# Constant multiplies on TensorE in the setup and between the stages, and setup loads on two queues

**Profile.** One profiled execution on the slowest core, in us unless ns is written; L12 is line 12 of the kernel. 1 busy time (PEld: TensorE's weight loads), 2 busy tenths in 40 slices (PEclk: granted clock), 3 DMA queues, 4 the chain that ended last, 5 costly groups with the idle time before them and its releaser, 6 DMA issues.

```text
span 491.2 us, 10753 instructions
## 1 busy us (share of the span) xinstructions
PE 417.1 (85%) x3096; PEld 382.8 (78%) x3096; DVE 294.0 (60%) x718; ACT 246.1 (50%) x591; POOL 308.2 (63%) x266
## 2 busy tenths in 40 slices
PE   3999998989899881489998998999989999889960
PEld 3999988989899881478777887888878878778840
DVE  2434586979789797645554654655555565545640
ACT  2435453553545441345555665656646556546550
POOL 0246584856648556537667776767577676676772
PEclk9999999999899995599999999999999999989995
DMA  6577757484766722347977887878878888777785
GB/s 219 186 220 227 242 172 241 146 269 129 224 195 191 244 79 68 108 125 137 194 139 150 154 135 141 164 118 162 155 119 151 163 131 150 154 121 141 123 155 63
DMA packets 36688, 78.70 MB, mean 160 GB/s; under 512 B 9248, under 2 KB 9632, under 8 KB 36016
## 3 DMA queue, kind: packets, MB, share of 16 engines
q0 software_dynamic: 16512, 39.64, 44.3%
q1 hardware_dynamic: 20144, 38.67, 25.3%
HBM read 50.90 MB, written 35.78 MB: 176 GB/s over the span
## 4 chain that ended last, share of the span: by engine, by line
DMA 42%; issue 17%; DVE 12%; PE 10%; POOL 7%; ACT 6%; SPq 2%; POOLq 1%; ACTq 1%; DVEq 1%
DMA out<-y_out,scatter_ix 25%; DMA rows<-xc_rows,gather_ix 9%; DMA x_in<-in_xT 6%; ACT y_out L614 3%; PE ps_xc L983 3%; PE ps_rows L1099 2%; POOL norms L366 2%; POOL x_lo L359 2%; DVE inv_norm L684 2%; DVE logits L693 1%; POOL out L445 1%; DMA bias_col<-in_base_bT 1%; DVE logits L697 1%; DVE row_hot L758 1%; DVE xc L674 1%
## 5 line engine op out<-in xcount | busy, mean ns | idle before, releaser
L445 POOL DMA_INDIRECT out<-y_out,scatter_ix x70 | 112.1, 1601 | 56.6 <-issue 26.4
L437 POOL DMA_INDIRECT rows<-xc_rows,gather_ix x76 | 77.8, 1024 | 31.3 <-issue 19.8
L359 POOL TENSOR_TENSOR x_lo<-x_in,x_hi 128x512 fp32r<-128x512 f32 x32 | 44.0, 1378 | 65.1 <-ACT x_hi L499 65.1
L975 PE MATMUL ps_hid<-g_hi,w_hi 128*128 128x256 f32 x288 | 81.6, 283 | 2.2 <-DVE g_lo L924 2.2
L976 PE MATMUL ps_hid<-g_lo,w_hi 128*128 128x256 f32 x288 | 81.3, 282 | 0.0
L977 PE MATMUL ps_hid<-g_hi,w_lo 128*128 128x256 f32 x288 | 81.3, 282 | 0.0
L1099 PE MATMUL ps_rows<-ident,rows 128*128 128x128 f32 x296 | 45.6, 291 | 27.8 <-DMA rows<-xc_rows,gather_ix 27.7
L918 DVE COPY gate_table<-rows 128x8 f32 (+1 forms) x74 | 14.8, 203 | 86.8 <-DMA rows<-xc_rows,gather_ix 82.4
L1099 PEld LDWEIGHTS ps_rows<-ident,rows 128*128 128x128 f32 x296 | 32.8, 145 | 37.6 <-issue 31.5
L975 PE MATMUL ps_y<-w_hi,h_hi 128*128 128x512 f32 x144 | 60.4, 419 | 0.0
L924 DVE TENSOR_TENSOR g_lo<-ps_rows,g_hi 128x512 fp32r<-128x512 f32 x74 | 48.2, 687 | 18.7 <-ACT g_hi L600 18.4
(11 more groups left out here) (136 smaller groups left out, 909.1 us busy)
## 6 DMA issues: line engine op xcount, KB each, us to landing
x_in<-in_xT SPq DMA_DIRECT2D x32, 256.0 KB, 4.3
w_raw<-in_weights SPq DMA_DIRECT2D x16, 512.0 KB, 4.9
xc_rows<-xc SPq DMA_DIRECT2D x32, 256.0 KB, 2.3
out<-in_x SPq DMA_DIRECT2D x30, 256.0 KB, 3.9
b_sb<-in_b SPq DMA_DIRECT2D x8, 256.0 KB, 4.2
rows<-xc_rows,gather_ix POOLq DMA_INDIRECT x76, 4.3
out<-y_out,scatter_ix POOLq DMA_INDIRECT x70, 5.0
base_nat<-in_base_w SPq DMA_DIRECT2D x1, 1024.0 KB, 7.0
```

Source lines behind the costliest of these rows:

```text
L359: pool.tensor_tensor(x_lo[t // 2 % 2][:, t % 2, :, :], x_in[t % 2][:], x_hi[t // 2 % 2][:, t % 2, :, :].bitcast(F32), ALU.subtract).then_i ...
L437: pool.indirect_dma_start(rows[a][:], None, xc_rows, bass.IndirectOffsetOnAxis(ap=gather_ix[a][:, 0:1], axis=0))\
L445: pool.indirect_dma_start(out, bass.IndirectOffsetOnAxis(ap=ix[a][:, 0:1], axis=0), y[a][:], None, compute_op=ALU.add).then_inc(scattered[ ...
L975: pe.matmul(dst, sta[0], mov[0], start=start, stop=False)
```

**Starting point.**

| what | value |
|---|---|
| median of 3 runs | 492.79 us (491.7 to 493.23) |
| the profiled execution's own time | 493.05 us |
| span of the profile | 491.2 us |
| TensorE busy | 417.1 us, 85% |
| VectorE, ScalarE, GpSimd busy | 294.0, 246.1, 308.2 us |
| granted TensorE clock, 180 to 185 us | 1.00 of full speed |
| granted TensorE clock, 185 to 190 us | 0.61 |
| granted TensorE clock, 190 to 210 us | 0.50 |
| DMA busy share, 0 to 10 us and 10 to 20 us | 0.57 and 0.91 |

**Task.**

```python
def cond(x, w, W_base, b_base, As, Bs):          # SCALING = 2
    out = einsum('btc,oc->bto', x, W_base) + b_base
    h = einsum('btc,erc->bter', x, As)
    return out + einsum('bter,eor,be->bto', h, Bs, w) * SCALING

def ffn(x, w1, b1, w2, b2, centroids, w_route):
    logits = einsum('bsd,ed->bse', normed(x), normed(centroids)) \
           + einsum('bsd,ed->bse', x, w_route)
    gates = top_2_softmax(logits)
    h = gelu(einsum('bsd,edh->bseh', x, w1) + b1)
    return einsum('bse,bsed->bsd', gates, einsum('bseh,ehd->bsed', h, w2) + b2)

out = x + ffn(cond(x, cond_8, ...), ...)
```

**Change tried.** TensorE multiplies a tile of ones by itself, repeated over 512 columns, into the PSUM tile ps_lora: 8 times at the start, 4 times behind the transposes of the low-rank weights, 22 times behind the token stage, 14 times behind the lists of the last batch but one, and 18 times behind the first expert's list. The results are not read. Six of the setup's loads are issued by ScalarE; base_nat comes ahead of the low-rank weights, in two pieces, and base_sb in four pieces, each with its own semaphore. The low-rank B product of the router moves behind the base weights' products, and the copies and splits on VectorE and ScalarE follow that order.

```diff
--- before.py
+++ after.py
@@ -165,8 +165,9 @@
         lora_in = sem("lora_in")
         cond_in = sem("cond_in")
         small_in = sem("small_in")
-        base_in = sem("base_in")
+        base_in = [sem(f"base_in{k}") for k in range(4)]
         bias_in = sem("bias_in")
+        bias_col_in = sem("bias_col_in")
         b1_in = sem("b1_in")
         router_in = sem("router_in")
         nat_in = sem("nat_in")
@@ -298,12 +299,10 @@
             load(router[E:E2, :], w_route, router_in)
             load(ident[:], consts[:, IDENT:IDENT + P], router_in)
             load(cond_sb[:, 0:B], cond, cond_in)
+            load(base_nat[:, 0:2, :], base_w[:, 0:2 * D].rearrange(chunks, k=2), base_nat_in)
             load(a_raw[:], lora_a, a_in)
-            load(b_nat[:], lora_bT.rearrange(chunks, k=KC), nat_in)
-            load(base_nat[:], base_w.rearrange(chunks, k=KC), base_nat_in)
-            load(bias_col[:], base_bT, base_nat_in)
-            load(x_in[0][:], x_tile(0), x_loaded[0])
-            load(base_sb[:, :, 0:D], base_wT.rearrange(chunks, k=KC), base_in)
+            for k in range(2):
+                load(base_sb[:, k, 0:D], base_wT[:, k * D:(k + 1) * D], base_in[k])
             load(x_in[1][:], x_tile(1), x_loaded[1])
             load(b_sb[:, 0:D], lora_b, lora_in)
             load(bias[:, 0:D], base_b.partition_broadcast(P), bias_in)
@@ -486,6 +485,13 @@
         @block.scalar
         def _(act):
 
+            act.dma_start(base_nat[:, 2:4, :], base_w[:, 2 * D:4 * D].rearrange("p (k o) -> p k o", k=2)).then_inc(base_nat_in, 16)
+            act.dma_start(b_nat[:], lora_bT.rearrange("p (k o) -> p k o", k=KC)).then_inc(nat_in, 16)
+            act.dma_start(x_in[0][:], xT[0:P, :].rearrange("p (k t) -> p k t", k=KC)).then_inc(x_loaded[0], 16)
+            for k in range(2, 4):
+                act.dma_start(base_sb[:, k, 0:D], base_wT[:, k * D:(k + 1) * D]).then_inc(base_in[k], 16)
+            act.dma_start(bias_col[:], base_bT).then_inc(bias_col_in, 16)
+
             act.wait_ge(setup_step, 1)
             act.activation(c_norm[:, 1:2], c_norm[:, 0:1], ACT.Sqrt).then_inc(c_sum, 1)
             act.wait_ge(router_in, ROUTER)
@@ -539,13 +545,14 @@
             act.wait_ge(a_turned, 1)
             act.activation(a_hi[:].rearrange("p k r -> p (k r)"), ps_xc[0][:, 0, :], ACT.Copy).then_inc(a_hi_done, 1)
             x_high(0, 0)
-            x_high(1, 1)
             for k in range(KC):
-                act.wait_ge(router_kept, 3 + k)
+                act.wait_ge(router_kept, 2 + k)
                 act.activation(base_hi[:, k, :], base_sb[:, k, :], ACT.Copy).then_inc(base_hi_done, 1)
-                if k == 1:
-                    act.wait_ge(lora_in, 16)
-                    act.activation(b_hi[:], b_sb[:], ACT.Copy).then_inc(b_hi_done, 1)
+                if k == 0:
+                    x_high(1, 1)
+            act.wait_ge(lora_in, 16)
+            act.wait_ge(router_kept, 2 + KC)
+            act.activation(b_hi[:], b_sb[:], ACT.Copy).then_inc(b_hi_done, 1)
             act.wait_ge(setup_step, 9)
             lora_high(0, 0, 0)
             x_high(2, 2)
@@ -789,25 +796,24 @@
             vec.wait_ge(a_hi_done, 1)
             vec.tensor_tensor(a_lo[:].rearrange("p k r -> p (k r)"), ps_xc[0][:, 0, :],
                               a_hi[:].rearrange("p k r -> p (k r)").bitcast(F32), ALU.subtract).then_inc(a_lo_done, 1)
-            vec.wait_ge(router_made, 2)
-            vec.tensor_copy(b_sb[:, D:WIDE], ps_xc[0][:, 1, 0:E2]).then_inc(router_kept, 1)
-            vec.wait_ge(base_nat_in, BASE_NAT)
-            step(vec.tensor_copy(bias_nat[:], bias_col[:].unsqueeze(2).to_broadcast([P, KC, P])))
-
             def base_low(k):
                 vec.wait_ge(base_hi_done, k + 1)
                 vec.tensor_tensor(base_lo[:, k, :], base_sb[:, k, :], base_hi[:, k, :].bitcast(F32), ALU.subtract)\
                     .then_inc(base_lo_done, 1)
 
-            vec.wait_ge(base_in, 16)
             for k in range(KC):
-                vec.wait_ge(router_made, 3 + k)
+                vec.wait_ge(router_made, 2 + k)
+                vec.wait_ge(base_in[k], 16)
                 vec.tensor_copy(base_sb[:, k, D:WIDE], router_base_at(k)).then_inc(router_kept, 1)
                 if k:
                     base_low(k - 1)
+            vec.wait_ge(router_made, 2 + KC)
+            vec.tensor_copy(b_sb[:, D:WIDE], ps_xc[0][:, 1, 0:E2]).then_inc(router_kept, 1)
+            vec.wait_ge(bias_col_in, 16)
+            step(vec.tensor_copy(bias_nat[:], bias_col[:].unsqueeze(2).to_broadcast([P, KC, P])))
+            base_low(KC - 1)
             vec.wait_ge(b_hi_done, 1)
             vec.tensor_tensor(b_lo[:], b_sb[:], b_hi[:].bitcast(F32), ALU.subtract).then_inc(b_lo_done, 1)
-            base_low(KC - 1)
             lora_low(0, 0, 0)
             vec.wait_ge(router_made, 3 + KC)
             vec.tensor_copy(bias[:, D:WIDE], ps_xc[1][:, 0, 0:E2]).then_inc(router_kept, 1)
@@ -1030,6 +1036,14 @@
                                          start=(t == 0), stop=(t == TB - 1))
                 last.then_inc(listed, 1)
 
+            def keep_warm(count):
+
+                for i in range(count):
+                    pe.matmul(ps_lora[:].rearrange("p (r c) -> p r c", r=D // P), ones[:], ones[:].unsqueeze(1).to_broadcast([P, D // P, P]),
+                              start=True, stop=True)
+
+            pe.wait_ge(setup_step, 4)
+            keep_warm(8)
             pe.wait_ge(setup_step, 12)
             turned = ps_list[:, 0:2, :].rearrange("p a c -> p (a c)")
             for k in range(KC):
@@ -1040,11 +1054,8 @@
             for k in range(KC):
                 last = pe.transpose(ps_xc[0][:, 0, k * P:(k + 1) * P], a_raw[:, k * P:(k + 1) * P], ident[:])
             last.then_inc(a_turned, 1)
+            keep_warm(4)
             pe.wait_ge(router_kept, 1)
-            pe.wait_ge(nat_in, 16)
-            for k in range(KC):
-                last = pe.matmul(ps_xc[0][:, 1, 0:E2], b_nat[:, k, :], routerT[:, k, :], start=(k == 0), stop=(k == KC - 1))
-            last.then_inc(router_made, 1)
             pe.wait_ge(base_nat_in, BASE_NAT)
 
             def base_rows(c):
@@ -1055,8 +1066,12 @@
 
             for c in range(KC):
                 base_rows(c)
+            pe.wait_ge(nat_in, 16)
+            for k in range(KC):
+                last = pe.matmul(ps_xc[0][:, 1, 0:E2], b_nat[:, k, :], routerT[:, k, :], start=(k == 0), stop=(k == KC - 1))
+            last.then_inc(router_made, 1)
             pe.wait_ge(setup_step, 13)
-            pe.wait_ge(router_kept, 3)
+            pe.wait_ge(router_kept, 2)
             for k in range(KC):
                 last = pe.matmul(ps_xc[1][:, 0, 0:E2], bias_nat[:, k, :], routerT[:, k, :], start=(k == 0), stop=(k == KC - 1))
             last.then_inc(router_made, 1)
@@ -1067,7 +1082,7 @@
                 for t in range(TB):
                     n = b * TB + t
                     if t == 0 and not before:
-                        pe.wait_ge(router_kept, 2)
+                        pe.wait_ge(router_kept, 2 + KC)
                     if t == 1 and not before:
                         pe.wait_ge(router_kept, 3 + KC)
                     linear(n, b, t, t == 0 and not before and isinstance(n, int) and n == 0)
@@ -1081,14 +1096,18 @@
                         rank_tokens(b - 1)
 
             over_batches(pe, batch)
+            pe.wait_ge(lora_lo_done, 2 * B)
+            keep_warm(22)
             rank_tokens(B - 1)
             make_lists(B - 2)
+            keep_warm(14)
 
             pe.wait_ge(first_hots, 3)
             pe.wait_ge(list_summed, B)
             for t in range(TB):
                 last = pe.matmul(ps_list[:, 0, :], row_hot[:, t, 0, :], col_hot[:, t, 0, :], start=(t == 0), stop=(t == TB - 1))
             last.then_inc(first_listed, 1)
+            keep_warm(18)
             pe.wait_ge(list_summed, B + 1)
 
             def turn_rows(g, a):
```

**Estimate beforehand.** The prediction took the setup to be bound by TensorE's wait for base_nat and bias_col and by the lower clock, with TensorE idling between the stages. Sum: 492.8 - 3 (setup) - 1.3 (between stages) = 488.5 us, range 485 to 492.4.

**After the run.** The kernel now needs 0.80% more time.

| | before | after |
|---|---|---|
| median | 492.25 us (4 runs, 490.01 to 493.23) | 496.47 us (4 runs, 493.93 to 498.64) |
| ratio after / before | | 1.0080, 95% interval 1.0041 to 1.0118 |
| the profiled execution's own time | 493.05 us | 493.93 us |
| span of the profile | 491.2 us | 492.1 us |
| TensorE busy | 417.1 us | 431.9 us |

The change makes the kernel slower by 0.8%. The profiled execution of the changed kernel is the shortest of its four, so its span understates the loss; where the loss arises is read from the starts in the table. The first linear output is 2.53 us late, and the lag has grown to 3.68 us when the linear layer ends. Medians in this document are over all executions, while ratios and their intervals use the executions in the fast state alone, so a ratio need not be the quotient of two medians.

The account below looks back on a forecast made before the run.

Parts of the forecast that it names:

- the lead of the setup: Setup, before the first linear output: earlier base_nat and the clock holding for part of the products gain 3 us.
- base_nat lands near 8 us: Setup: base_nat, loaded first on two queues, lands near 8 us instead of a wait until 10.80; its products start near 9.5.
- The router's delay: Setup: ScalarE issues six loads ahead of its square root, delaying the router by 1.5 us.
- The B product's cost: Setup: the b_nat product, 1.73 us before the wait for base_nat, now stands behind base_nat's products and gives back some gain.
- the clock would hold for part of the products: Setup, TensorE's products and adapters: the full clock holds for part of them, 3 us gained.
- The lower clock throughout: Setup: if all 48 products and the adapters run at the low clock, the linear part begins 2 us later.
- The 1.3 us forecast between the stages: Token to expert stage: faster up matmuls free the transposes 2.1 us sooner; VectorE's list limits the gain to 1.3 us.
- a lead is carried on: Linear part: the next x tiles are loaded behind the first output, so the setup's lead, 3 us, is carried on.
- The way to the other side: Multiplies fail to raise the setup clock, router and added products cost 2 us, stage change under 1: 494 us; slower 0.09.

**Why the prediction missed: the lead of the setup was a lag.**

The main cause of the measured 0.8% is that the setup's chain, from the first loads to the first linear output, has become longer instead of shorter: VectorE's first output comes at 28.84 us instead of 26.31. Two parts of the change lengthen it, and either one is enough for that: the order, in which the router's product with the low-rank B (the B product) moved behind its products with the base weights (the base products, which read base_nat), and the loads on two queues. The order is shown to cost time: put alone into the kernel before, with no load and no multiply changed, it took 497.31 us against 493.45 (ratio 1.0060, interval 1.0023 to 1.0097), with the first output at 29.69 us. The loads are shown to lengthen the setup: with them and the multiplies, but the old order, the first output came at 31.07 us; what that costs in time stayed open (491.47 us beside 487.23, without an interval).

The two do not add. Before, the B product ran while TensorE waited for base_nat, and cost nothing. Moved behind the base products it costs 1.5 to 1.7 us, and bias_nat, an operand of the next product that VectorE makes only behind it, another 0.6. With the new loads A, the low-rank weights whose transposes stand ahead of the base products on TensorE, lands at about 11.4 us, after base_nat, so the wait is gone and the B product is on the chain in either place, as are the four constant multiplies behind A's transposes (1.71 us). The loads and the order together, without multiplies, gave a first output at 30.49 us, near the 29.69 of the order alone.

Point by point:

- **That base_nat lands near 8 us, and the base products start near 9.5: this step failed.** They started at 14.11 us, 4.6 us later than that. The slower half of base_nat landed at 10.6 us, no earlier than the whole of it before (about 10.4). And the sum left out A: its load went from 2.7 to 8.5 us, to 11.45 us, behind half of base_nat on its own queue and beside the bulk of the other. On the path stood the load that had not been asked after.
- **The router's delay, put at 1.5 us, was 3.3** (its transposes at 8.75 instead of 5.41 us), but it was not on the path, as A came later. It was sized by ScalarE's issuing, and for that alone it was near: ScalarE was done with its loads and first square root at 5.18 us, 1.7 us behind the 3.45 us at which it squared the router's rows before. The rest is late landings: of the router's rows and the identity, and last of cond_sb, 4 KB that VectorE scales ahead of the router and that landed 5.7 us after its issue instead of 1.7. These loads ran beside ScalarE's. The Trainium skill ("DMA: Bandwidth & Descriptors", Issuing engines are not separate DMA queues) says that DMAs of several issuing engines run on the same 16 engines and interleave, so that a second issuer saves only issue time; the 5.7 us of cond_sb, which kept its place in its own queue, and the unmoved landing of base_nat agree.
- **The B product's cost, taken from its row, held**: 1.48 us in the changed kernel, 1.72 where the order was put alone. The 0.6 us for bias_nat behind it were missed.
- **That the clock would hold for part of the products held in the changed kernel's profile**: base and B products took 5.27 us where at the lower clock they take 8.5 (five at 1.71), 3.3 us less where 3 were forecast. But it is no property of the kernel, and so in part luck: in three of the five profiles with the multiplies these products ran at the lower clock throughout, in one of them with the same loads and the same multiplies at nearly the same times.
- **The lower clock throughout, said to make the linear part 2 us late, does not follow from a start at 9.5 us.** From there six groups of eight products at 1.71 us and 2.7 us of adapters would end at 22.5 us, by this estimate 0.4 us behind the 22.06 us of before.
- **The 1.3 us forecast between the stages were 0.8 in the changed kernel's profile** (28.03 us from the last linear matmul to the expert stage's third gather, 28.79 before), **and no gain is shown**: that stretch took 28.03 to 29.28 us in the five profiles with the multiplies and 27.04 to 29.80 in the three without. The mis-sized term is the up product, the expert's first: its 24 matmuls were to go from 0.21 to 0.12 us each and save 2.1 us, and it took 4.46 us instead of 4.81. The clock fell three matmuls into it, when the last constant multiply lay over 5 us back and TensorE had done little since, and rose again for the last five; before, the last five already did, so not all 24 had something to give.
- **That a lead is carried on held for the lags, but not for a small lead**: in the changed kernel the lag is 2.53 us at the first output, 3.68 at the last linear matmul, 2.92 at the third gather. In the five other profiles with a lag the third gather was late by the lag of the first output to within 1.2 us; with the multiplies alone a lead of 0.72 us had become a lag of 0.42. Beyond the third gather one profile does not tell: from there to the end the spans of the kernels before and after are 279.8 and 277.8 us, and in the six other kernels, with the same expert stage, they are 272.1 to 287.8. The ratio over the runs agrees with the 2.92 us, which are 0.6% of the time.

The way to the other side that the prediction named, a delayed router and added products for 2 us, named the added products rightly, but made the loss hang on the multiplies failing to raise the clock. In the changed kernel's one profiled execution they raised it, and the lag was there all the same; that execution is the shortest of its four, and what the clock did in the other three is not shown. Without any multiplies the same loads and order took 497.60 us against 493.14 (ratio 1.0069, interval 1.0031 to 1.0107), so the loss does not need them. Alone the multiplies took 491.44 us against 493.14, ratio 0.9957 with an interval that ends at 0.9997.

**What to carry to other kernels.**

Before loads are moved to a second queue, list for each the engine that waits and what stands ahead of that wait in program order: a small load is delayed by bulk on the other queue (cond_sb, 1.7 to 5.7 us), and it is the last load on the chain that sets the start. A was delayed more, but it was also moved behind half of base_nat on its own queue, and the runs do not tell the two apart. A product that sits in a wait is free only there; moved behind the thing waited for, it costs its whole duration and that of whatever follows it on the other engines. The constant multiplies between the stages ended 5 us before the work that they were for, and most of that work ran at the lower clock in all five profiles; whether multiplies closer to it would help was not tried.

**What the runs showed of the hardware.**

- Two DMA queues do not move the bulk faster: about 400 GB/s was reached before as after, and 0.5 MB on one queue took 4.3 to 4.5 us when it was issued first, 7.8 to 8.8 us when megabytes of the other queue ran beside it. The Trainium skill ("DMA: Bandwidth & Descriptors", Queues, rings and completion order) says that each DMA engine goes round robin between its queues by packets; the trace shows landings as that would give, not the packets.
- A load of 4 KB, the fourth on SyncE's queue and issued at 1.93 to 1.95 us in every kernel, landed 5.6 to 5.7 us after its issue in the three profiles in which ScalarE's bulk loads were issued from 0.74 us on, and 1.6 to 1.7 us after it in the five others.
- The same eight constant multiplies, from 1.44 us on and 3.59 us long, were followed by A's transposes at 0.66 us for four in one profile and at 1.11 us in another.
- With the multiplies alone the granted clock fell between 12 and 13 us, after 1 to 2 us of base products without a pause; in the changed kernel it fell between 18 and 19 us, about 4 us into the same chain of products.
- The same load of base_nat, on the same queue and in the same place, landed 5.4, 7.0, 8.1 and 8.2 us after its issue in four profiles, the two long ones in the kernels with the new order.
